# Quantised attention: zeroed places by transfer, and a turned tile copied one step later

**Trace summary.** How to read it: one execution, slowest core, us unless ns; L and a number is a source line. 1 busy time by engine, 2 the same in 40 slices (tenths; PEclk the granted TensorE clock), 3 DMA queues, 4 the chain that set the end, 5 groups by cost and what they waited for, 6 DMA issues and landing times. The chain is left out here.

```text
span 765.6 us, 14553 instructions
## 1 busy us (share of the span) xinstructions
PE 639.1 (83%) x4576; PEld 463.8 (61%) x4576; DVE 420.0 (55%) x1098; ACT 261.1 (34%) x644; POOL 191.5 (25%) x223
## 2 busy tenths in 40 slices
PE   6699998949988999999919325587699999999991
PEld 6689997938854555555504214374377777777771
DVE  0156664147847565655657899587544444444440
ACT  0123333314531111111129694542134444434340
POOL 3012221042322000000034351000334554455422
PEclk9799999558989999999965555555899999999997
DMA  9833221245002000000000053797113323322323
GB/s 287 152 93 99 84 82 23 56 111 74 6 1 33 0 1 0 1 1 0 0 2 0 14 54 49 187 276 252 50 26 50 46 43 50 51 43 46 50 22 98
DMA packets 93960, 48.14 MB, mean 63 GB/s; under 512 B 68037, under 2 KB 86630, under 8 KB 93862
## 3 DMA queue, kind: packets, MB, share of 16 engines
q1 hardware_dynamic: 80498, 33.52, 18.5%
q0 software_dynamic: 10048, 11.51, 8.8%
q10 hardware_dynamic: 3348, 2.28, 1.3%
HBM read 35.52 MB, written 13.31 MB: 64 GB/s over the span
## 5 line engine op out<-in xcount | busy, mean ns | idle before, releaser
L1866 POOL DMA_INDIRECT sums_of<-xn,token_i x39 | 61.8, 1584 | 99.8 <-ACT xn L1844 94.4
L1775 PE MATMUL bank<-weights,big 128*128 x468 | 82.7, 327 | 1.4 <-ACT big L1835 1.4
L1026 DVE SCALAR_TENSOR_TENSOR h<-bank,comb,h 128x192 f32<-128x192 f32 x144 | 50.4, 410 | 56.1 <-PE bank L940 56.1
L1775 PEld LDWEIGHTS bank<-weights,big 128*128 128x128 f32 x468 | 75.1, 190 | 2.2 <-issue 2.2
L927 PE MATMUL bank<-xnT,weights 128*128 128x512 f32 x144 | 69.8, 608 | 0.5 <-PEq L490 0.5
L968 ACT ACTIVATE qks<-bank 128x512 f32<-128x512 f32 x36 | 21.5, 597 | 131.4 <-PE bank L931 127.6
L940 PEld LDWEIGHTS bank<-weights,qks 128*128 128x128 f32 x288 | 46.9, 193 | 28.9 <-issue 19.0
L940 PE MATMUL bank<-weights,qks 128*128 128x192 f32 x288 | 57.7, 344 | 2.6 <-DVE h L1026 2.6
L1750 PE MATMUL bank<-qks,big 128*128 x156 | 57.0, 488 | 0.8 <-ACT big L1821 0.7
L1859 POOL DMA_INDIRECT xnT<-x_rows,token_i x39 | 38.2, 980 | 74.4 <-DVE token_i L1625 62.8
L1835 ACT ACTIVATE big<-bank,b1c 128x128 f32<-128x128 f32 x117 | 34.4, 365 | 46.7 <-PE bank L1764 46.7
(11 more groups left out here) (292 smaller groups left out, 1195.5 us busy)
## 6 DMA issues: line engine op xcount, KB each, us to landing
xload<-in_x SPq DMA_DIRECT2D x16, 384.0 KB, 3.2
weights<-in_L_ffn_W SPq DMA_DIRECT2D x8, 576.0 KB, 7.3
big<-in_L_tok_proj_weight SPq DMA_DIRECT2D x4, 576.0 KB, 8.2
qks<-in_L_ffn_W SPq DMA_DIRECT2D x4, 576.0 KB, 5.2
qks<-in_L_ffn_W SPq DMA_DIRECT2D x12, 192.0 KB, 5.7
v_scratch<-vt POOLq DMA_DIRECT2D x32, 48.0 KB, 2.1
pos_scratch<-big SPq DMA_DIRECT2D x8, 192.0 KB, 1.9
xload<-pos_scratch SPq DMA_DIRECT2D x8, 192.0 KB, 2.8
```

Source lines behind the costliest of these rows:

```text
L1026: nc.vector.scalar_tensor_tensor(tile, bank[6 + k // 2][:, (k % 2) * E:(k % 2 + 1) * E], comb[:, ds(blk * TPB + k, 1), e:e + 1].rearrange( ...
L1775: mm = nc.tensor.matmul(bank[6 + u][:, 0:E], hiddenT[:, u, c * P:(c + 1) * P], w2_all[:, ds(expert, 1), c, :].rearrange("p a n -> p (a n)" ...
L1866: pool.indirect_dma_start(out=sums_of, out_offset=bass.IndirectOffsetOnAxis(ap=token_i[:, t:t + 1], axis=0), in_=xn[:, t % 2, :], in_offse ...
```

**Old kernel.**

| what | us |
|---|---|
| time of the kernel, median of 3 (range) | 766.7 (765.87 to 767.06) |
| the profiled execution's own time | 767.22 |
| its span | 765.6 |
| query stage, first lift starts | 392.19 |
| lower of tiles 0, 1, 2, 3 takes | 0.72, 1.36, 1.36, 0.26 |
| GpSimd fills | 391.98 to 398.85 |
| GpSimd additions, 16 | 406.29 to 415.21 |
| query stage, ScalarE's last copy_qk ends | 426.67 |
| query stage, VectorE's last reduction ends | 429.37 |
| first work of the next stage | 431.08 |
| mean granted TensorE clock, 400 to 420 / 420 to 430 | 0.50 / 0.67 |
| DMA engines' busy share, 400 to 430 | 0.00 |

**Reference program.**

```python
def fake_quant(x, bits=Q_BITS):
    qmax = 2.0 ** (bits - 1) - 1.0
    scale = jnp.maximum(jnp.max(jnp.abs(x)) / qmax, 1e-08)
    q = jnp.clip(jnp.round(x / scale), -qmax - 1.0, qmax) * scale
    return x + jax.lax.stop_gradient(q - x)
...
qkv = fake_quant(x) @ fake_quant(w_qkv) + b_qkv
qkv = qkv.reshape(B, N, 3, H, hd).transpose(2, 0, 3, 1, 4)
q, k, v = (qkv[0], qkv[1], qkv[2])
attn = jnp.einsum('bhnd,bhmd->bhnm', fake_quant(q), fake_quant(k))
attn = attn * scale
attn = fake_quant(jax.nn.softmax(attn, axis=-1))
out = jnp.einsum('bhnm,bhmd->bhnd', attn, fake_quant(v))
out = out.transpose(0, 2, 1, 3).reshape(B, N, C)
out = fake_quant(out) @ fake_quant(w_proj) + b_proj
```

**Change tried.** The five fills leave GpSimd; the sync engine issues five transfers instead, each from the first of the seven places to one of the other five, and the next stage's loads into the places wait for them. On ScalarE the copy of a turned tile moves from one step behind its lift to two.

```diff
         PLACES = len(places16)
+        zeroed = sem("zeroed")
...
+            @block.sync
+            def _(sp):
+                for place16 in places16[2:]:
+                    sp.dma_start(place16, places16[0]).then_inc(zeroed, 16)
+
             @block.gpsimd
             def _(pool):
-                for place16 in places16[2:]:
-                    nc.gpsimd.memset(place16, 0.0)
                 for t in range(NT):
                     nc.gpsimd.tensor_tensor(h[:, t, :], h[:, t, :], bproj[:, :], ALU.add)
...
-                unrolled(NT, [(copy_qk, 6), (copy_x, 1), (lift, 0)])
+                unrolled(NT, [(copy_qk, 6), (copy_x, 2), (lift, 0)])
...
             @block.sync
             def _(sp):
+                sp.wait_ge(zeroed, 16 * (PLACES - 2))
                 for n in range(PLACES):
                     sp.wait_ge(v_stored16[n % 2], 64 * (n // 2 + 1))
                     load_v16(sp, n)
```

**Predicted.** From the first projection the prediction took ScalarE as full at 1.65 us a step in the query stage. Its terms, -2.7 - 3.0 + 1.8 - 1.0 = -4.9 us, led to 761.8 us, range 759.6 to 764.2.

**Outcome.** The edit saved 0.54% of the run time.

The kernel took 762.05 us (median of 6, 760.83 to 762.38) against 766.18 us of the kernel before in the same session (764.58 to 767.06): ratio 0.9946, interval 0.9933 to 0.9958, that is 4.1 us less (3.2 to 5.1). The profiled execution has a span of 760.7 us against 765.6.

A forecast was written before the change was run, and what follows sets the result against it.

The forecast's parts named there:

- The first projection waits for four turned and copied tiles.: Query stage start-up: the first projection needs four turned and copied tiles; it moves from 402.55 to about 396.8.
- GpSimd's fills hold the early lowerings up and cost 2.7 us on the path.: Query stage start-up: three lowerings wait for fills; removing these gives back 0.46 + 1.10 + 1.10 = 2.7 us.
- The later copy breaks the chain copy, lift, lower, turn, and gives 3 us more in the start-up.: Query stage filling: a step needs about 0.9 us of ScalarE against 1.65; four such steps give 3 us.
- ScalarE is full at 1.65 us a step, so the later copy cannot shorten the steps.: Query stage from the first projection: 0.77 + 0.38 + 0.53 us less overlaps fill ScalarE's 1.65 us; no work removed.
- The copy of a group's fourth tile comes too late for the next group's first projection; three waits of 0.6 us, 1.8 us, of which VectorE's backlog swallows 1.0.: Query stage's group boundaries: ScalarE idles some 0.6 us at each of three, 1.8 us; VectorE's later end absorbs about 1.
- GpSimd's additions cost nothing worth a term, at most 0.35 us for a lowering.: Query stage: additions may start earlier; a lowering beside them was at most 0.35 us longer; no term in the sum.
- The transfers cost nothing.: Query stage: five transfers of 590 KB run on idle DMA engines, first reader 40 us later; nothing put down.
- The gain reaches the end.: Stages after the query stage start from barriers and their own progress, so the 4.9 us gain should reach the end.
- The rival, a longer stretch at the half clock in the later stages: Expert stage opens some ten microseconds longer at half of TensorE's clock; then about 769 us; slower was given 0.02.

**Why the prediction was right, and where it missed.**

The prediction was 761.8 us, and the kernel took 762.05. The main cause of the 4.1 us is the start-up of the query stage: the first projection starts 4.41 us after the first lift instead of 10.36. Both parts of the change are needed for that: the transfers take GpSimd's fills off the early lowerings, and the later copy lets two tiles overlap in the chain that each passes (lift on ScalarE, lowering on VectorE, turn on TensorE, copy on ScalarE). With the later copy alone the start-up was 7.29 us and the kernel took 763.45; with the transfers alone 8.10 us and 763.48; the kernel before took 765.93 beside them.

- *The first projection waits for four turned and copied tiles.* Nearly. It started 0.24 us after TensorE's fifth turn (402.31 to 402.55 before, 396.04 to 396.28 after), which stands ahead of it in TensorE's list, while the fourth tile's copy had ended 1.02 us before it in the kernel before. So the fifth lowering counts too: with the transfers alone it met GpSimd's first addition, took 0.65 us, and 0.39 us of the gain was lost.
- *GpSimd's fills hold the early lowerings up and cost 2.7 us on the path.* This held. With the transfers in their place and nothing else changed, the fourth lowering started 2.65 us sooner after the first lift. Before the change, a lowering that began just after a fill did took 1.36 us, as long as a fill, and 0.26 alone. The Trainium skill ("SBUF — State Buffer", section "Who interferes with whom") says that VectorE's two-port modes, which it says `tensor_scalar` can enter, and GpSimd exclude each other for a whole instruction. The trace agrees: 1.36 against 1.37 to 1.49 for one fill.
- *The later copy breaks the chain copy, lift, lower, turn, and gives 3 us more in the start-up.* This held, with a little more than forecast: with the fills gone in both, the start-up was 8.10 us with the copy one step behind and 4.41 with two, 3.69 us less. Of that 0.39 us is the held-up lowering of the run with one step, so 3.30 us belong to the chain. With the fills kept, the later copy shortened the start-up by 3.07 us, but there the pace was that of the fills, 1.43 us a tile.
- *ScalarE is full at 1.65 us a step, so the later copy cannot shorten the steps.* This is the step that failed. After the change a ScalarE step from 401.01 to 402.40 took 1.39 us, and without the additions two steps away from a boundary took 3.17 us, not 3.30. The 1.65 us before was the chain through VectorE and TensorE: in the kernel before, from start to start, 0.28 us from copy to lift, 0.57 to lowering, 0.31 to turn and 0.49 to the next copy. The same 1.65 us stood between lowerings in the start-up, where ScalarE had no queries and keys to copy. Later that copy fitted into the gap of this chain, so the profile showed almost no idle time. I had added the mean times of 0.77, 0.38 and 0.53, though each began about 0.1 us before the one ahead of it had ended, 0.3 us a step; the distance from start to start is what to add.
- *The copy of a group's fourth tile comes too late for the next group's first projection; three waits of 0.6 us, 1.8 us, of which VectorE's backlog swallows 1.0.* The cause was right: the first projection of each later group waited for ScalarE's copy of a turned tile, and with the copy two steps behind for the first four tiles alone, the waits went and this part of the stage took 26.69 us. The terms were not. ScalarE waited 0.74, 0.74 and 1.18 us there, 2.66 in all, and VectorE swallowed nothing: from the thirteenth copy of queries and keys, the first behind the third boundary, to the closing reduction it was 6.01 us against 6.03 before, and 6.03 with the copy two steps behind for the first four tiles alone. VectorE's last reduction had ended 2.7 us behind ScalarE's last copy before the change because TensorE's last projections ran at a granted clock of 1.00, and ScalarE was done 3.30 us after it began its thirteenth copy; after the change they ran at 0.50, ScalarE needed 4.29 us, and VectorE ended 1.7 us behind. What gave time back were the shorter steps between the boundaries. The net cost of the later copy was 0.93 us, near the 0.8 forecast, by luck.
- *GpSimd's additions cost nothing worth a term, at most 0.35 us for a lowering.* Too small. Moved up by 7.4 us, they stretched four lowerings to 0.73, 0.43, 0.71 and 0.70 us, and two steps of ScalarE grew from 1.78 to 2.24 and 2.22 us. Without them the stage took 0.90 us less (31.85). The kernel before had one such lowering and lost 0.35 us. With the transfers alone, lowerings beside the additions took 0.28 us but for the one of 0.65.
- *The transfers cost nothing.* This held. They moved five times 576 KB, landing after a median of 8.0 us for four and 9.5 for the last, while lowerings beside them took 0.26 us. The Trainium skill says in the same section of "SBUF — State Buffer" that DMA has ports of its own beside the engines'. The trace agrees: those lowerings took 0.26 us at a DMA share of 0.77 from 391.5 to 397.
- *The gain reaches the end.* It did: 336.2 us from the stage's closing reduction to the end before, 336.1 after. The rival, a longer stretch at the half clock in the later stages, did not come: the granted clock was 0.50 in both kernels from 440 to 520, and both left it near the end of the same piece of work, at 533.8 before and 529.6 after, 4.2 us apart where the work itself lay 4.8 apart.

The closeness of the total is partly luck. The forecast was 4.9 us less, and 4.1 were measured; 761.8 lies so near 762.05 because it was counted from 766.7, the median of three runs of the kernel before, and six runs gave 766.18. Inside the stage, which lost 4.46 us, two errors partly cancelled: the start-up gave 0.25 us more than forecast, and the rest of the stage took 1.49 us back and not 0.8, mostly through GpSimd's additions.

**What to carry to other kernels.**

Before calling an engine full, measure the distance from start to start of its instructions in a stretch where its inputs are known to be ready; sums of mean times hide waits where instructions overlap (here 1.68 us summed against 1.39 from start to start). A deeper lag pays while a pipeline fills, and costs where a consumer needs a whole group at once: here a lag of two for the first group and one after it took the stage to 31.11 us, against 32.75 with two throughout and 34.60 with one throughout; part of that is that the additions then held up one lowering and not four. Filling work on GpSimd beside VectorE's short conversions cost up to one GpSimd instruction for each of them here (1.36 us beside fills of 1.37 and more, 0.26 alone); moving it to the DMA engines took that off the path, but also moved what stood behind it on GpSimd to a busier place.

**What the runs showed that I had not expected.**

- GpSimd's first addition starts late, whatever stands ahead of it: 7.4 us after the last fill before the change, 7.2 with the later copy alone, and 7.3 us after the barrier (391.6 to 398.92) where nothing stands ahead. The profile calls it issue. In the kernel before, a single packet of the instruction queue, 0.02 MB, lies in this gap; whether it is what the engine waits for wasn't tried.
- Whether additions of 0.56 us hurt lowerings depends on how the steps fall on them. At 1.66 us a step, three additions (1.67 us) fit one step, and after one held-up lowering the others took 0.27 to 0.29 us. At the unequal steps after the change, three more were held up. That the two periods lock is an inference from these numbers; no run varied the period alone.
